# Token mixes of a macaron block: the difference of neighbouring tokens replaced by two scaled shares, one on ScalarE and one on VectorE

**Profiler page.** The page is one execution under the profiler, slowest core; times in us unless marked ns, Lnnn a source line. Parts: engine busy times, 40 slices in busy tenths (PEclk is TensorE's granted clock), DMA queues, the critical chain, the costliest instruction groups (busy, mean ns, idle before and its releaser), DMA issues.

```text
span 199.2 us, 3057 instructions
## 1 busy us (share of the span) xinstructions
PE 185.5 (93%) x1014; PEld 129.0 (65%) x1014; DVE 155.5 (78%) x370; ACT 113.8 (57%) x201; POOL 62.7 (31%) x91
## 2 busy tenths in 40 slices
PE   7869799989899998989999999999999998989994
PEld 2335448844343897879447898898988446874393
DVE  2798987998949989999545999475867996778943
ACT  2348688748598504459365362347965786666500
POOL 3815446262056330740441110545005910031000
DMA  5999780000000000000000000000000000002003
GB/s 159 303 241 194 244 337 3 2 0 3 0 0 0 2 5 0 0 0 0 3 0 0 0 0 3 2 0 2 3 0 0 0 0 0 3 18 89 0 3 105
DMA packets 4351, 8.59 MB, mean 43 GB/s; under 512 B 496, under 2 KB 2672, under 8 KB 4080
## 3 DMA queue, kind: packets, MB, share of 16 engines
q1 hardware_dynamic: 3328, 6.16, 8.6%
q0 software_dynamic: 720, 2.16, 5.7%
q10 hardware_dynamic: 288, 0.08, 0.2%
HBM read 9.51 MB, written 1.05 MB: 53 GB/s over the span
## 4 chain that ended last, share of the span: by engine, by line
PE 53%; DVE 27%; issue 10%; ACT 6%; DMA 2%; POOL 0%; DVEq 0%
PE bank L1295 12%; PE bank L1368 11%; PE bank L1308 8%; PE bank L1425 7%; PE bank L1353 4%; PE bank L1379 4%; DVE mixed L901 3%; PE bank L1262 3%; PE bank L1339 2%; DVE stats L808 2%; DVE inner L901 2%; PE bank L1391 2%; DMA X<-in_x 2%; DVE mixed L916 2%; ACT sig_bf L601 1%
## 5 line engine op out<-in xcount | busy, mean ns | idle before, releaser
L1308 PE MATMUL bank<-actT_bf,expert_gu 128*128 128x512 bf16 x176 | 42.8, 380 | 3.5 <-DVE e_inv L909 1.5
L601 ACT ACTIVATE sig_bf<-bank 128x512 bf16<-128x512 f32 x44 | 26.0, 596 | 12.0 <-PE bank L1308 8.5
L1308 PEld LDWEIGHTS bank<-actT_bf,expert_gu 128*128 128x128 bf16 x176 | 15.5, 98 | 26.5 <-DVE inner L901 4.5
L370 POOL TENSOR_TENSOR rstd<-var_eps,minus_half 128x2 f32<-128x2 f32 x16 | 12.4, 773 | 28.2 <-DVE var_eps L825 26.4
L1425 PE MATMUL bank<-val_hi,silu_hi 128*128 128x256 f32 x64 | 18.5, 289 | 0.5 <-DVE silu_lo L1029 0.5
L1425 PE MATMUL bank<-val_lo,silu_hi 128*128 128x256 f32 x64 | 18.1, 283 | 0.0
L1425 PE MATMUL bank<-val_hi,silu_lo 128*128 128x256 f32 x64 | 18.1, 283 | 0.0
L901 DVE TENSOR_TENSOR inner<-sig_bf,bank 128x512 bf16<-128x512 bf16 x22 | 14.8, 682 | 3.2 <-ACT sig_bf L601 3.2
L901 DVE TENSOR_TENSOR mixed<-sig_bf,bank 128x512 bf16<-128x512 bf16 x22 | 14.8, 682 | 1.9 <-ACT sig_bf L601 1.8
L1020 DVE TENSOR_TENSOR inner<-inner,bank 128x512 f32<-128x512 f32 x16 | 10.3, 682 | 6.0 <-ACT inner L667 6.0
L667 ACT ACTIVATE inner<-bank 128x512 f32<-128x512 f32 x16 | 9.0, 598 | 10.2 <-PE bank L1295 8.6
(11 more groups left out here) (129 smaller groups left out, 434.2 us busy)
## 6 DMA issues: line engine op xcount, KB each, us to landing
expert_gu<-in_expert_gu POOLq DMA_DIRECT2D x3, 384.0 KB, 7.2
X<-in_key SPq DMA_DIRECT2D x1, 1024.0 KB, 5.1
val_stage<-in_val SPq DMA_DIRECT2D x1, 1024.0 KB, 7.6
result<-X SPq DMA_DIRECT2D x3, 256.0 KB, 2.2
expert_down<-in_expert_down POOLq DMA_DIRECT2D x1, 704.0 KB, 10.1
X<-in_x SPq DMA_DIRECT2D x2, 256.0 KB, 3.5
X<-in_x SPq DMA_DIRECT2D x1, 512.0 KB, 8.1
kv_w<-in_rkv SPq DMA_DIRECT2D x1, 512.0 KB, 5.9
```

The source lines that it names most:

```text
L370: g.tensor_tensor(rstd[:, q, 0, tiles], var_eps[:, q, 0, tiles], minus_half[:, tiles], ALU.pow).then_inc(rstd_ready, 1)
L601: a(sig_bf[:, n % 2, :], ring_bank(n, 0)[:, :], ACT.Sigmoid).then_inc(act_read_ring, 1)
L1308: last = mm(ring_bank(n, side)[:, :], expert_gu[:, c, side, k, :], actT_bf[:, j % 2, k, :], start=(k == 0), stop=(k == KH - 1))
```

**Timings so far.**

| what | value |
|---|---|
| median of 3 runs | 200.89 us (200.86 to 201.22) |
| the profiled execution | 200.97 us, span 199.2 us |
| TensorE busy | 185.5 us, 93% of the span |
| VectorE (DVE) busy | 155.5 us, 78% |
| ScalarE (ACT) busy | 113.8 us, 57% |
| GpSimd (POOL) busy | 62.7 us, 31% |
| chain that ended last | PE 53%, DVE 27%, issue 10%, ACT 6%, DMA 2% |

**Task.**

```python
h = _layer_norm(x, ln1_g, ln1_b)
hh = _time_shift(h)
k = (h * tm_mk + hh * (1 - tm_mk)) @ Wk.T
v = (h * tm_mv + hh * (1 - tm_mv)) @ Wv.T
r = (h * tm_mr + hh * (1 - tm_mr)) @ Wr.T
...
x = x + jax.nn.sigmoid(r) * wkv @ Wo.T
h = _layer_norm(x, ln2_g, ln2_b)
hh = _time_shift(h)
kk = (h * cm_mk + hh * (1 - cm_mk)) @ Wkey.T
kv = jax.nn.silu(kk) @ Wval.T
sr = jax.nn.sigmoid((h * cm_mr + hh * (1 - cm_mr)) @ Wcr.T)
x = x + sr * kv
```

**Patch.** Before, VectorE took `delta = h - hh` and then `delta * m + hh` for every mix. Now ScalarE writes `h * m` into the destination, and VectorE adds `hh * (1 - m)` in place. `1 - m` for the five mix vectors is computed once, early on VectorE, as `one_minus`. The waits for free buffers move from VectorE to ScalarE with the first write. `logitsT`, which had shared the delta buffer, gets a buffer of its own.

```diff
-        delta = sb("delta", [P, KH, S])
+        logitsT = sb("logitsT", [P, S])
+        one_minus = sb("one_minus", [P, 5, KH])
...
+            def mix_part(dst, m, k):
+                a(dst, hT[:, k, 1:S + 1], ACT.Copy, scale=vec[:, m, k:k + 1]).then_inc(part_ready, 1)
+            def part_of_mixed(b, w, chunks=range(KH)):
+                if b:
+                    act.wait_ge(ring_filled, 2 * STEP["rkv"[w], b - 1, 0] + 2)
+                for k in chunks:
+                    act.wait_ge(hT_copied, 2 * KH * b + k + 1)
+                    mix_part(mixed[:, w, k, :], (MIX_R, MIX_K, MIX_V)[w], k)
+            def part_of_cr(b, chunks=range(KH)):
+                if b:
+                    act.wait_ge(cr_made, 2 * b)
+                for k in chunks:
+                    act.wait_ge(hT_copied, KH * (2 * b + 1) + k + 1)
+                    mix_part(cr_in[:, k, :], CMIX_R, k)
+            def part_of_key(b):
+                for k in range(KH):
+                    act.wait_ge(hT_copied, KH * (2 * b + 1) + k + 1)
+                    mix_part(key_in[:, k, :], CMIX_K, k)
... (ScalarE's queue)
             expert(1, 2)
             copy_hT(0, G1, B1, [0])
+            part_of_mixed(0, 0, [0])
             expert(1, 3)
             copy_hT(0, G1, B1, [1])
-            experts(1, 4, 7)
+            part_of_mixed(0, 0, [1])
+            expert(1, 4)
+            part_of_mixed(0, 1)
+            expert(1, 5)
+            part_of_mixed(0, 2)
+            expert(1, 6)
...
-            copy_hT(1, G2, B2)
+            for k in range(KH):
+                copy_hT(1, G2, B2, [k])
+                part_of_cr(0, [k])
+            part_of_key(0)
...
-            copy_hT(2, G1, B1)
+            for k in range(KH):
+                copy_hT(2, G1, B1, [k])
+                part_of_mixed(1, 0, [k])
+            part_of_mixed(1, 1)
+            part_of_mixed(1, 2)
...
-            copy_hT(3, G2, B2)
+            for k in range(KH):
+                copy_hT(3, G2, B2, [k])
+                part_of_cr(1, [k])
+            part_of_key(1)
... (VectorE's functions)
-            def take_delta(chunks=range(KH)):
-                for k in chunks:
-                    deltas[0] += 1
-                    dve.wait_ge(hT_copied, deltas[0])
-                    v.tensor_tensor(delta[:, k, :], hT[:, k, 1:S + 1], hT[:, k, 0:S], ALU.subtract).then_inc(delta_ready, 1)
             def mix_into(dst, m, k):
-                return v.scalar_tensor_tensor(dst, delta[:, k, :], vec[:, m, k:k + 1], hT[:, k, 0:S], ALU.mult, ALU.add)
+                return v.scalar_tensor_tensor(dst, hT[:, k, 0:S], one_minus[:, m - MIX_R, k:k + 1], dst,
+                                              ALU.mult, ALU.add)
             def mix(b, w):
-                if b:
-                    dve.wait_ge(ring_filled, 2 * STEP["rkv"[w], b - 1, 0] + 2)
+                if b == 0 and w == 0:
+                    dve.wait_ge(consts_ready, 6)
                 for k in range(KH):
-                    dve.wait_ge(delta_ready, KH * 2 * b + k + 1)
+                    dve.wait_ge(part_ready, 5 * KH * b + KH * w + k + 1)
... (mix_key and mix_cr wait for part_ready likewise; VectorE's queue)
+            v.tensor_scalar(one_minus[:, :, :], vec[:, MIX_R:CMIX_R + 1, :], -1.0, 1.0,
+                            ALU.mult, ALU.add).then_inc(consts_ready, 1)
...
             inner_offset(2)
-            take_delta([0])
-            expert(1, 3)
-            take_delta([1])
-            expert(1, 4)
+            experts(1, 3, 5)
             mix(0, 0)
... (take_delta() also leaves the queue ahead of mix_cr(0), mix(1, 0) and mix_cr(1))
```

More of the change, by code:

```diff
@@ L210, in macaron_kernel @@
         cr_in = e2_inv
-        logitsT = delta[:, 0, :]
         sig_f = cr_in
@@ L278, in macaron_kernel @@
         ffn_done = sem("ffn_done")
-        delta_ready = sem("delta_ready")
+        part_ready = sem("part_ready")
         mixed_ready = sem("mixed_ready")
@@ L933, in ffn_stats @@
                 finish_half(LN_OF_MIX[j], q)
-            deltas = [0]
-            def take_delta(chunks=range(KH)):
-                for k in chunks:
-                    deltas[0] += 1
-                    dve.wait_ge(hT_copied, deltas[0])
-                    v.tensor_tensor(delta[:, k, :], hT[:, k, 1:S + 1], hT[:, k, 0:S], ALU.subtract).then_inc(delta_ready, 1)
             def mix_into(dst, m, k):
-                return v.scalar_tensor_tensor(dst, delta[:, k, :], vec[:, m, k:k + 1], hT[:, k, 0:S], ALU.mult, ALU.add)
+                return v.scalar_tensor_tensor(dst, hT[:, k, 0:S], one_minus[:, m - MIX_R, k:k + 1], dst,
+                                              ALU.mult, ALU.add)
             def mix(b, w):
-                if b:
-                    dve.wait_ge(ring_filled, 2 * STEP["rkv"[w], b - 1, 0] + 2)
+                if b == 0 and w == 0:
+                    dve.wait_ge(consts_ready, 6)
                 for k in range(KH):
-                    dve.wait_ge(delta_ready, KH * 2 * b + k + 1)
+                    dve.wait_ge(part_ready, 5 * KH * b + KH * w + k + 1)
                     mix_into(mixed[:, w, k, :], (MIX_R, MIX_K, MIX_V)[w], k).then_inc(mixed_ready, 1)
@@ L992, in mix_key @@
                 for k in range(KH):
-                    dve.wait_ge(delta_ready, KH * (2 * b + 1) + k + 1)
+                    dve.wait_ge(part_ready, KH * (5 * b + 4) + k + 1)
                     mix_into(key_in[:, k, :], CMIX_K, k).then_inc(key_in_ready, 1)
             def mix_cr(b):
-                if b:
-                    dve.wait_ge(cr_made, 2 * b)
                 for k in range(KH):
-                    dve.wait_ge(delta_ready, KH * (2 * b + 1) + k + 1)
+                    dve.wait_ge(part_ready, KH * (5 * b + 3) + k + 1)
                     mix_into(cr_in[:, k, :], CMIX_R, k).then_inc(cr_in_ready, 1)
@@ L1136, in _ @@
             finish_ffn(1, 0, stats=False)
-            take_delta()
             mix_cr(0)
```

**Effect.** The edit cost 1.0% of the run time.

The kernel with the change takes 203.06 us in the median (202.88 to 203.38, 4 runs), against 200.91 us before (200.86 to 201.22, 4 runs): a ratio of 1.0105, 95% interval 1.0088 to 1.0123. The forecast was 202.7 us, range 201.3 to 203.8.

What follows compares the result with a forecast made beforehand. The prediction took the engines' hand-over around the four mixes as the bound, in the first mix also the ScalarE and VectorE queues. 1.3 + 0.45 + 0.1 = 1.85 us slower gave 202.7 us, range 201.3 to 203.8.

Steps and rivals of the forecast that it cites:

- First mix: Time mix of batch 0: two ScalarE parts ahead of expert 4's sigmoid start the mix and the projection 1.3 us later.
- the delay carries to the end: Behind the first mix's projection TensorE is nearly continuous, so the 1.3 us were carried to the kernel's end.
- The three later mixes: Other three mixes: alternating copies and parts, then a mix, take 3.7 us against about 3.5; some 0.15 each, together 0.45.
- The 0.65 us: Time taken for one ScalarE part, from the copy from SBUF to actT_hi that took 1.29 us for two.
- 0.1 us of cost for computing one_minus: Early on VectorE: the constant one_minus adds an estimated 0.1 us.
- VectorE's relief: First mix: the 1.4 us taken from VectorE is no help, as VectorE would only wait.

**Why the prediction was right, and which terms were off.**

**The main cause.** The change moves work from VectorE, where the removal alone was worth 2.1 us, to ScalarE, where the added parts cost 4.85 us: without the twenty ScalarE parts the kernel took 198.21 us, with them 203.06, and with the old mixes in the same surroundings (the new buffers and the early one_minus instruction) 200.32. Relief and parts net to 2.74 us of loss, the surroundings gave 0.64 back, and the change came out 2.15 us slower. ScalarE had no room where the parts were put, because every mix begins with ScalarE's own copies, and in the first mix the sigmoids of the experts share its queue.

**First mix, forecast 1.3 us: right.** The claim was that two parts ahead of expert 4's sigmoid hold up that expert's product on VectorE and, behind it, the mix. The sigmoid came 1.59 us later (0.26 of it there already at the first copy, so 1.33 for two parts), VectorE idled 1.22 us for it, and the projection of r started at 52.45 in place of 51.00 us. With the change in the first mix alone the kernel took 201.48 us, 1.16 us above the old mixes in the same surroundings. With each pair of parts put one sigmoid later in ScalarE's queue that projection started at 51.33 us. So the order sets where the delay shows; but the time fell only to 202.44 us, since the parts then held up the sigmoids of r. With a copy of 1.9 us moved out of ScalarE's queue as well, the output projection was only 0.17 us later than before, down from 1.45. (That kernel as a whole took 203.08 us, since the GpSimd step that had to move with the copy then held up a norm on VectorE.) So what is short in the first mix is ScalarE's time, not the hand-over.

**That the delay carries to the end: right.** It was 1.45 us at the projection of r and 1.45 us at the output projection 14 us later. With the change in the first mix alone the projection of r came 1.25 us later than with the old mixes in the same surroundings, and the last output sum 1.22 us later.

**The three later mixes, forecast 0.45 us: mis-sized, it was 1.4 us.** With only the first mix put back, the kernel took 201.73 us, 1.41 us above the old mixes in the same surroundings. In the trace after the change the way from the first copy's start to the projection grew by 0.25, 0.36 and 0.64 us; the other 0.16 us cannot be placed in it. The forecast added two copies of 0.78 us, two parts of 0.65 and a mix of 0.74 to 3.6 us, took 3.7 with hand-overs, and carried 0.15 us a mix, where its own 3.7 less 3.5 before makes 0.2. From the first copy's start to the second mix's end it measured 3.74, 3.85 and 4.14 us. So the first of the three came nearly as added up, and the two of batch 1 did not. The term that was too small is the part. The 0.65 us was half the time of two copies that multiply by no per-partition vector and took 0.63 us each; a part, which does, took 0.71 us, and the mix behind it started 0.75 to 0.76 us behind the part's start. And a part reads what the copy ahead of it wrote: in five of the six cases it started 0.80 to 0.87 us behind the copy's start, where 0.78 was taken, while instructions that do not depend on each other followed 0.61 to 0.63 us behind a part. So instructions that depend on each other lose the overlap that a row of independent ones shows. The Trainium skill, "ScalarE: Activation LUTs", section "What ACT_TABLE_LOAD costs", gives 186 ns and 0.833 ns per element, 93 ns for each per-partition operand, and 93 ns of overlap between neighbours; for 512 elements and one such operand that is an estimate of 705 ns, 612 ns from start to start. The trace agrees, with 706 to 726 ns for the parts that write mixed, and 0.61 to 0.63 us between the starts of neighbours that do not depend on each other.

The sixth case, in the last of these mixes, is a part 1.1 us behind the copy's start, 0.3 us more than the others, in the chain of the kernel after:

```profile
121.33 0.77 ACT hT L548
122.10 0.02 issue
122.12 0.02 ACTq L566
122.14 0.33 issue
122.47 0.73 ACT e_inv L553
```

The same gap stood there with the parts one sigmoid later, and with the copy of 1.9 us moved besides; with the first mix put back it was not there, and the part started 0.86 us behind the copy. In each of the three traces that have the gap a transfer of 8 KB on an instruction queue (q14) starts 0.64 us behind the gap's end, at 123.11, 122.79 and 123.22 us; with the first mix put back such a transfer starts at 128.88 us and none stands here. So the reading of ScalarE's own instructions is a candidate. It was not tested, and the cause stays open.

**A term that was left out: the surroundings, -0.64 us.** The sum had 0.1 us of cost for computing one_minus and nothing for moving buffers. With the old mixes, the one_minus tile and instruction, and a buffer of its own for logitsT, the kernel took 200.32 us, against 200.96 before, and the same 24 value products took 2.74 us in place of 2.88. That the kernel came out near the forecast is in part luck: the later mixes were 1 us too small in the sum, and the surroundings took 0.6 us back. Why the products run faster is not shown. Whether it is the buffers' places or the early instruction was not separated, and these two cannot be all of it: with the same buffers and early instruction 48 of these products took 5.66 us in the kernel after and 5.46 with the parts one sigmoid later, against 5.75 before.

**VectorE's relief, forecast as no help in the first mix: borne out.** Without the parts the projection of r in batch 0 started 0.25 us earlier, and 0.22 us of that was there already at the start of the run.

**What to carry to other kernels.**

Before work is moved to an engine that is less busy on average (57% here against 78%), look at its queue in the very stretch: if the chain already starts on that engine, or its queue there runs without a gap, the moved work lands on the path, as it did here. A new instruction is priced by a row with the same operands (here one that reads a per-partition vector), and one that depends on the step ahead of it on the same engine at start to start of dependent instructions, not at the pitch of a row of independent ones. When parts of a change do not add up to the whole, run what surrounds it (new buffers, new constants) with the old code.

**What the runs showed of the hardware that was not expected.**

- Value products on TensorE took 2.74 us for 24 in place of 2.88, at the same granted clock of 1.000, in a kernel that differs from the kernel before only in buffers and one early VectorE instruction; kernels that share both differ among themselves as well (48 products in 5.46 or 5.66 us). The cause is open.
- Four norm instructions on VectorE took 3.31 in place of 1.54 us while GpSimd subtracted two 128x512 fp32 tiles (2.55 us); the last of them ended at 75.30 us, GpSimd at 75.15. The kernel before has such a case on its path too: at 81.97 us a VectorE instruction on 128x2 numbers took 2.25 us, in place of 0.17 elsewhere, and ended at 84.22, while GpSimd worked on 128x1024 numbers from 81.78 to 84.20; the kernel after has the same, with 2.24 us. The Trainium skill, "SBUF — State Buffer", section "Who interferes with whom", states that a VectorE tensor_scalar in a two-port mode and a GpSimd instruction hold a shared pair of ports by turns, and that the later one waits for the whole of the earlier. The traces agree in the time; the mode is not shown in them.
